# Residual rows of the cross attention written by TensorE as products with the identity

**Profiler page.** One profiled execution on the slowest core, in us unless ns is written; L12 is line 12 of the kernel. 1 busy time (PEld: TensorE's weight loads), 2 busy tenths in 40 slices (PEclk: granted clock), 3 DMA queues, 4 the chain that ended last, 5 costly groups with the idle time before them and its releaser, 6 DMA issues.

```text
span 86.9 us, 2116 instructions; the slowest of 8 cores (86.1 to 86.9 us)
## 1 busy us (share of the span) xinstructions
PE 75.8 (87%) x901; PEld 56.7 (65%) x901; DVE 50.0 (58%) x123; ACT 42.5 (49%) x74; POOL 20.7 (24%) x35
## 2 busy tenths in 40 slices
PE   3968968998999999999999969599997999999910
PEld 1335636674886869796778846467654999899800
DVE  1030589998008594607699697699997822170070
ACT  6002033217798822386969220892989351743400
POOL 6900000500000203910000400994026326020020
PEclk9999999999999999999999999999999999999998
DMA  0989999889998000000000000000000000001001
GB/s 1 306 162 331 343 352 270 182 174 290 354 370 317 8 0 4 0 8 0 0 8 0 0 0 8 0 0 0 4 8 0 0 0 0 0 8 60 0 0 60
DMA packets 2457, 7.88 MB, mean 91 GB/s; under 512 B 272, under 2 KB 528, under 8 KB 2064
## 3 DMA queue, kind: packets, MB, share of 16 engines
q1 hardware_dynamic: 2448, 7.75, 29.6%
HBM read 7.48 MB, written 0.26 MB: 89 GB/s over the span
## 4 chain that ended last, share of the span: by engine, by line
PE 57%; DVE 16%; issue 9%; DMA 7%; ACT 3%; POOL 2%; SPq 1%; POOLq 1%; DVEq 0%
PE ps L248 55%; DMA qk<-in_qk 7%; DVE rneg L778 7%; DVE probs L796 3%; ACT probs L583 2%; PE ps L251 2%; POOL rstd L1099 2%; DVE xn L825 1%; DVE acc L799 1%; DVE stats L819 1%; SPq L239 1%; POOLq L162 1%; DVE out_rows L838 1%; ACT l_kT L589 1%; ACT sa_normT L607 1%
## 5 line engine op out<-in xcount | busy, mean ns | idle before, releaser
L583 ACT ACTIVATE probs<-ps 128x1024 f32<-128x1024 f32 x24 | 23.6, 1026 | 8.7 <-PE ps L248 8.7
L1099 POOL TENSOR_TENSOR rstd<-mv,neg_half 128x1 f32<-128x1 f32 x8 | 5.1, 635 | 49.2 <-DVE mv L822 49.2
L796 DVE TENSOR_SCALAR probs<-probs 128x1024 f32<-128x1024 f32 x16 | 11.4, 728 | 4.1 <-ACT probs L583 4.1
L778 DVE TENSOR_REDUCE rneg<-ps 128x4 f32<-128x1024 f32 x8 | 9.4, 1219 | 1.0 <-PE ps L248 1.0
L248 PEld LDWEIGHTS ps<-ca_normT,w 128*128 128x128 f32 x64 | 8.4, 191 | 0.7 <-issue 0.2
L799 DVE STREAM_TRANSPOSE acc<-ps 128x256 f32<-128x256 f32 x12 | 5.2, 437 | 6.1 <-PE ps L248 6.0
L248 PE MATMUL ps<-ca_normT,w 128*128 128x128 f32 x64 | 8.7, 277 | 0.0
L819 DVE BATCH_NORM_STATS2 stats<-ps 128x6 f32<-128x256 f32 x8 | 3.5, 433 | 8.7 <-PE ps L248 8.7
L248 PE MATMUL ps<-w,hidden 128*128 128x256 f32 x32 | 8.4, 380 | 0.0
L612 ACT ACTIVATE hidden<-ps,wo_pack 128x128 f32<-128x128 f32 x16 | 5.5, 369 | 5.3 <-PE ps L248 5.2
L248 PEld LDWEIGHTS ps<-w,hidden 128*128 128x128 f32 x32 | 5.4, 191 | 0.4
(11 more groups left out here) (96 smaller groups left out, 126.8 us busy)
## 6 DMA issues: line engine op xcount, KB each, us to landing
w<-in_L_xattn_w SPq DMA_DIRECT2D x2, 1024.0 KB, 19.1
rows<-in_rows SPq DMA_DIRECT2D x1, 1152.0 KB, 15.6
sa_in<-in_sa_in SPq DMA_DIRECT2D x1, 768.0 KB, 9.1
ca_kv<-in_ca_kv SPq DMA_DIRECT2D x1, 512.0 KB, 10.2
xq_pack<-in_xq SPq DMA_DIRECT2D x1, 386.0 KB, 3.7
ck<-in_ck SPq DMA_DIRECT2D x1, 384.0 KB, 5.6
wo_pack<-in_wo_l SPq DMA_DIRECT2D x1, 266.5 KB, 7.1
qk<-in_qk SPq DMA_DIRECT2D x1, 256.0 KB, 6.4
```

What stands on the lines that cost most here:

```text
L583: nc.scalar.activation(probs[2 * t + kt][:, 2 * p:2 * p + 2, :], ps[:, at:at + 2, :], ACT.Exp, scale=SCALE).then_inc(*ph.exp_done.next(t, ...
L778: nc.vector.tensor_reduce(rneg[:, t, half, 2 * p:2 * p + 2, :], ps[:, at:at + 2, :].rearrange("p j (e n) -> p j e n", e=EO), AX.X, ALU.max ...
L796: nc.vector.tensor_scalar(at, at, CLIP_LO, CLIP_HI, ALU.max, ALU.min).then_inc(*ph.clip_done.next(t, kt, p))
L1099: nc.gpsimd.tensor_tensor(rstd[:, t:t + 1], mv[:, t, 1:2], neg_half[:, t:t + 1], ALU.pow).then_inc(*rstd_done.next(t))
```

**Timings so far.**

- Time before, median of 3 runs: 88.95 us (88.86 to 89.51)
- The profiled execution's own time: 88.68 us
- Its span, slowest core: 86.9 us
- PE busy: 75.8 us (87%)
- DVE, ACT, POOL busy: 50.0, 42.5, 20.7 us
- Chain that ended last: PE 57%, DVE 16%, issue 9%, DMA 7%, ACT 3%, POOL 2%

**Task.**

```python
def layer_norm(x, g, b):
    mu = mean(x); var = mean((x - mu) ** 2)
    return (x - mu) / sqrt(var + EPS) * g + b

x = layer_norm0(ctx0 @ Wo + bo + q, gamma, beta)             # L0
a = mha(x, x, x, sa_wq, sa_wk, sa_wv, sa_wo, mask)
x = layer_norm(x + a, g1, be1)                               # this x is projected AND is the next residual
a = mha(x, ctx, ctx, ca_wq, ca_wk, ca_wv, ca_wo)             # clip of exp at e**-50, e**50
x = layer_norm(x + a, g2, be2)
ff = gelu(x @ w1 + b1) @ w2 + b2
x = layer_norm(x + ff, g3, be3)
```

**Modification.** For the cross attention alone, TensorE writes the residual rows into its output bank: two matmuls, with a 128x128 block of the turned rows `normT` as the stationary operand and the identity as the moving one, give the rows back. GpSimd's four operations that made them and ScalarE's two copies are gone, and with them the semaphores `xg_done` and `xo_done` of `sa` and `out_seeded` of `ca`. The tensor `resid_ca` and two of the nine vectors of the `rows` load are dropped. The products of tile 0 stand after the last product of probabilities and values of tile 0, those of tile 1 between `up(0, 2)` and `up(0, 3)`.

```diff
-ROW_VECTORS = ["L0_xattn_gamma", "L0_xattn_beta", "L1_xattn_g1", "L1_xattn_be1",
-               "L1_xattn_g2", "L1_xattn_be2", "L1_xattn_b2", "L1_xattn_g3", "L1_xattn_be3"]
+ROW_VECTORS = ["L0_xattn_gamma", "L0_xattn_beta", "L1_xattn_g2", "L1_xattn_be2", "L1_xattn_b2", "L1_xattn_g3", "L1_xattn_be3"]
...
+            def project_rows(ph, t):
+                normT = phases[phases.index(ph) - 1].normT
+                for k in range(KT):
+                    mm(ps[:, ph.bank["out"][t], k * P:(k + 1) * P], normT[:, k, tile(t)], ident[:], k == 0, False, shared=True)
...
             attend(ca, 0, 1, 1)
+            pe.wait_ge(*ca.acc_turned.at(0, 0))
+            project_rows(ca, 0)
             pe.wait_ge(loaded["wo_ca"], 16)
-            pe.wait_ge(*ca.out_seeded.at(0))
             pe.wait_ge(*ca.ctxT_out.at(0, 0))
             project_out(ca, 0, 0, first=True)
+            pe.wait_ge(*ca.exp_done.at(1, 1, 1))
             pe.wait_ge(*ca.acc_turned.at(0, 1))
-            pe.wait_ge(*ca.exp_done.at(1, 1, 1))
             scores(ca, 1, 0)
...
             up(0, 2)
+            project_rows(ca, 1)
             up(0, 3)
-            pe.wait_ge(*ca.out_seeded.at(1))
             pe.wait_ge(*ca.ctxT_out.at(1, 0))
             project_out(ca, 1, 0, first=True)
...
             exp(ca, 0, 1, 1)
-            act.wait_ge(*sa.xo_done.at(0))
-            act.wait_ge(*ca.acc_turned.at(0, 0))
-            seed_out(ca, 0)
...
             norm_columns(ca, 0)
-            seed_out(ca, 1)
...
             last_beta()
-            pool.wait_ge(*sa.xn_done.at(1))
-            scale_rows(sa, 1)
-            scale_rows(sa, 0)
-            pool.wait_ge(*sa.xg_done.at(0))
-            shift_rows(sa, 0)
-            shift_rows(sa, 1)
```

More of the change, by code:

```diff
@@ L76 @@
         **dict.fromkeys(("k_full", "q_full", "v_full", "out_full", "xnT_full", "k_out", "v_out", "out_seeded",
-                 "xT_out_1", "q_out", "stats_done", "mv_done", "xn_done", "xT_out_0", "rstd_done", "xo_done"),
+                 "xT_out_1", "q_out", "stats_done", "mv_done", "xn_done", "xT_out_0", "rstd_done"),
                         [(0,), (1,)]),
@@ L85 @@
                         [(0, 1), (0, 0), (1, 0), (1, 1)]),
-        "xg_done": [(1,), (0,)],
     },
@@ L90 @@
                         [(1,), (0,)]),
-        **dict.fromkeys(("q_full", "out_full", "xnT_full", "out_seeded", "xT_out_1", "q_out", "stats_done", "mv_done",
-                 "xn_done", "xT_out_0", "rstd_done", "xg_done", "xo_done"),
+        **dict.fromkeys(("q_full", "out_full", "xnT_full", "xT_out_1", "q_out", "stats_done", "mv_done", "xn_done",
+                 "xT_out_0", "rstd_done", "xg_done", "xo_done"),
                         [(0,), (1,)]),
@@ L148, in __init__ @@
         self.norm_done, self.ctxT_out = signal("norm_done"), signal("ctxT_out")
-        self.out_seeded, self.out_full, self.stats_done = signal("out_seeded"), signal("out_full"), signal("stats_done")
+        if name in ("l0", "sa"):
+            self.out_seeded = signal("out_seeded")
+        self.out_full, self.stats_done = signal("out_full"), signal("stats_done")
         self.mv_done, self.rstd_done = signal("mv_done"), signal("rstd_done")
@@ L152, in __init__ @@
         self.xT_out_0, self.xT_out_1 = signal("xT_out_0"), signal("xT_out_1")
-        self.xg_done, self.xo_done = signal("xg_done"), signal("xo_done")
+        if name in ("l0", "ca"):
+            self.xg_done, self.xo_done = signal("xg_done"), signal("xo_done")
         self.q = sb(f"{name}_q", [P, HALVES, EO, S])
@@ L172, in build @@
         x_rows, xn, xg = (sb(n, [P, T, D]) for n in ("x_rows", "xn", "xg"))
-        resid = [sb(f"resid_{n}", [P, T, D]) for n in ("l0", "sa", "ca", "ff")]
+        resid = {n: sb(f"resid_{n}", [P, T, D]) for n in ("l0", "sa", "ff")}
         xq0_pack, ck0 = sb("xq0_pack", [P, KT * (D + P) + 2 * HALVES]), sb("ck0", [P, KT, D + P])
@@ L618, in seed_out @@
             def seed_out(ph, t):
-                nc.scalar.copy(ps[:, ph.bank["out"][t], 0:D], resid[phases.index(ph)][:, t, :]).then_inc(*ph.out_seeded.next(t))
+                nc.scalar.copy(ps[:, ph.bank["out"][t], 0:D], resid[ph.name][:, t, :]).then_inc(*ph.out_seeded.next(t))
             def seed_down(t):
-                nc.scalar.copy(ps[:, BANKS["ff"]["down"][t], 0:D], resid[3][:, t, :]).then_inc(*down_seeded.next(t))
+                nc.scalar.copy(ps[:, BANKS["ff"]["down"][t], 0:D], resid["ff"][:, t, :]).then_inc(*down_seeded.next(t))
             act.wait_ge(zeros_ready, 1)
@@ L1092, in first_residual @@
             def first_residual():
-                nc.gpsimd.tensor_tensor(resid[0][:], x_rows[:], both(first_rows[:, 1, :]), ALU.add).then_inc(resid0_ready, 1)
+                nc.gpsimd.tensor_tensor(resid["l0"][:], x_rows[:], both(first_rows[:, 1, :]), ALU.add).then_inc(resid0_ready, 1)
             def last_beta():
@@ L1106, in shift_rows @@
                 beta = beta_b2[:] if ph is ca else row(GAMMA[ph.name][1])
-                nc.gpsimd.tensor_tensor(resid[phases.index(ph) + 1][:, t, :], xg[:, t, :], beta, ALU.add
+                nc.gpsimd.tensor_tensor(resid["sa" if ph is l0 else "ff"][:, t, :], xg[:, t, :], beta, ALU.add
                                         ).then_inc(*ph.xo_done.next(t))
```

**Predicted.** TensorE was taken to bound the kernel from 67.40 us to the last feed-forward product. The terms +0.44, +0.05 and -0.12 gave about +0.35 us, so 88.95 becomes 89.3 us, range 88.8 to 89.8.

**Effect.** The edit cost 0.58% of the run time.

The changed kernel takes 89.55 us, median of 12 runs, beside 88.84 for the kernel before on the same chip. The ratio of the two is 1.0058, 95% interval 1.0033 to 1.0083, or 0.52 us at 88.84. It leaves out the runs in which some cores took clearly longer than in the other runs of the same kernel (98.4 us before; 93.98 and 90.35 us after), which is why it says less than the 0.71 us between the medians. The prediction was 89.3 us, +0.35.

What follows compares the result with a forecast made beforehand.

Steps and rivals of the forecast that it cites:

- The second pair: Tile 1's products in the feed-forward, where TensorE has no idle time: they delay the end by their own length, about 0.44 us.
- The copy that ScalarE lost: ScalarE's copy, replaced by tile 1's products: claimed to be off the path that sets the end.
- The first pair: Tile 0's products ahead of the scores at 62.15: 0.44 us held by 0.61 us free on TensorE, delay 0 to 0.1.
- 0.22 us of output projection: Between attention records and scores at 62.15: the projection fills half of 0.44 us, 0.22 of the 0.83 us.
- The scores of tile 1 wait for VectorE's turned accumulator: TensorE at 62.15, behind the output projection: the scores were taken to wait for VectorE's turned accumulator.
- GpSimd's lost work: One VectorE clip of 1.04 us ahead of tile 1's query projection gets shorter: no more than about 0.12 us won.
- ScalarE's columns for the query projection: Tile 1's query projection: ScalarE's columns came 0.12 us before VectorE's, which limits the gain from a faster clip.
- The sum: Whole kernel: +0.44, +0.05, -0.12, about +0.35 us, so 88.95 becomes 89.3 us.

**Why the prediction was right in its direction and its main term, and wrong in two others.**

The kernel became slower by 0.52 us (ratio 1.0058, 1.0033 to 1.0083, which is 0.29 to 0.74 us) where 0.35 was forecast. The whole times can't tell 0.52 from 0.35; the starts of the same groups of instructions in both traces can, as they agree between the cores to about 0.01 us. The main cause is the pair of identity products for tile 1, which stands inside the feed-forward, where TensorE is never idle: that stretch, from its first record to its last group, grew from 13.96 to 14.40 us. With this pair alone on TensorE, and everything else as before, the stretch was 14.40 us and the ratio 1.0043 (1.0017 to 1.0068); with the pair moved into waits of TensorE ahead of the feed-forward the stretch was 13.96 again and the stretch ahead of it did not grow. The work is free where TensorE waits and costs its length where it doesn't.

- The second pair, tile 1's in the feed-forward, costs 0.44 us: right. It was sized by the spacing of the same form of record, four of 128 columns from 78.73 to 79.17, and measured 0.44. The copy that ScalarE lost was off the path, as said.
- The first pair, tile 0's behind its attention products, is hidden in gaps of TensorE, with 0 to 0.1 us of delay: wrong, and this is the step that failed. It measured +0.25 in the changed kernel and +0.26 with this pair alone. The reading took the 0.83 us from the end of the attention group (61.32) to the start of the scores of tile 1 (62.15) as free but for 0.22 us of output projection, which left 0.61 us for 0.44 us of products. It had halved the 0.44 us of four records because the half projection has two, but those have 256 columns each and take as long as four of 128 (0.43 us, from 79.36 to 79.79 in the changed kernel). The last 0.16 us of the 0.60 from the projection to the scores went with the changes of matmul shape on its two sides, which the sum put at nothing. So only the wait ahead of the projection was free, 61.55 - 61.32 = 0.23 us. In the changed kernel the pair takes 0.55 us and the projection behind it 0.52 instead of 0.60, so 0.47 us came in and 0.23 were free; these 0.24 us are the measured 0.25 but for rounding.
- The scores of tile 1 wait for VectorE's turned accumulator, as the row of the kernel before named it: nearly true there, and not what failed. With the scores put ahead of the half projection they began only 0.07 us earlier, so TensorE's own order set their start by no more than that. In the changed kernel the accumulator was ready 0.48 us ahead of them (61.40 and 61.88), and TensorE's order alone set it. Either way 0.55 + 0.52 us of TensorE's work do not fit into 0.83.
- What a change of matmul shape costs can be read from the same four records in three places: 0.45 us to the next start with their own shape on both sides (68.58), 0.55 behind a change (60.81), and 0.64 between two (with the second pair moved ahead of an attention group), so about 0.1 us each. Waits that are already met are not the reason: they also stand between groups of the feed-forward, as at 69.48, and the spacing there stays at 0.45.
- The Trainium skill, TensorEngine Tiling (Array Packing), Key Properties, says that a change of the tiling mode, and not only of the tile, drains TensorE. The trace agrees in so far as the first weight load behind such a change starts with its matmul (both 61.88), while inside the feed-forward it starts 0.11 us ahead (68.47 and 68.58).
- GpSimd's lost work gives back no more than about 0.12 us: the mechanism was right, but the bound was too low, as the gain was 0.18 us. Beside GpSimd's work three clips on VectorE took 1.04, 0.89 and 0.97 us, without it 0.69, 0.68 and 0.69. The forecast counted the first alone. That one gave 0.05 and not 0.12: ScalarE's columns for the query projection ended 0.12 us before VectorE's, as it said, but TensorE starts 0.14 us after ScalarE's end (56.51 and 56.65 in the changed kernel) and 0.06 after VectorE's (56.98 and 57.04 before). The other two stand ahead of the evacuation of tile 1's queries on VectorE, and in the kernel before the next scores waited for that: 0.13 us more, which the forecast left out. With GpSimd's four operations put back, and nothing reading them, the clips were back at 1.04, 0.89 and 0.97 us and the 0.18 us were lost again.
- The Trainium skill, SBUF — State Buffer, "SBUF: two separate sides", says that VectorE and GpSimd share a pair of SBUF ports as an exclusive lock: of a VectorE operation in a two-port mode and a GpSimd operation, whichever starts first has it for the whole instruction, and the other is blocked. The trace agrees: each of the three clips ended 0.55 us after the end of the GpSimd operation in which it began, and each GpSimd operation that began beside a clip 0.58 to 0.60 us after the clip's end, by all eight cores, where a clip alone takes 0.68 us and the operation 0.73. In which mode the clips run, no run here shows.
- The sum: +0.44 + 0.25 - 0.18 = +0.51, beside 0.52 in the table, and +0.44 + 0.05 - 0.12 as it was forecast (0.37, given as about 0.35). Two misses of opposite sign, +0.20 and -0.06, left it 0.15 to 0.17 short. That the second took something off the first was luck; the measured 89.55 us lies in the range of 88.8 to 89.8.

**What to carry to other kernels.**

Work moved to TensorE to spare other engines is paid for by its place: size it by the spacing of the same records, and look stretch by stretch whether TensorE is ever idle there. Count as free only what lies between the end of one group and the start of the next, with every group in between at the spacing of its own form, columns and not only records counted, and keep about 0.1 us for each change of matmul shape as measured here. And what leaves GpSimd is worth what it delays on VectorE, along the whole run of operations beside it and not only the first: here the clips, which read and write SBUF, and not the evacuations, which read PSUM.

**What the runs showed that I had not expected.**

Ahead of a change of matmul shape a row shows PEld idle for 0.33 us whether something is awaited (the accumulator, by the row of the kernel before) or not (61.88 and 60.23 in the changed kernel). Most of it is not lost time of TensorE, whose matmuls run meanwhile: the first load of the new shape starts only with its matmul.

VectorE's clips and GpSimd's operations take turns, and the one that begins first keeps its own length. So GpSimd pays too: its four operations for the cross attention's rows took 4.06 us beside the clips (1.86 and 2.20), while the same four for the self attention's rows, with no clip beside them, took 2.78 (from 34.45 to 37.24 in the kernel before).

The stretches of one kernel agree between its cores and between kernels to about 0.01 us, while whole times spread by some tenths. So a pair that costs 0.26 us was seen at once in the trace and not in the ratio of times, 0.9999 (0.996 to 1.0038).
